# The first tile's rows are turned ahead of the last piece of the output projection, and the small products around the turning are taken out

## The chip, the cores and the metric

The kernel runs on the 8 cores of one Trainium2 chip. Each core computes one of the 8 sequences of the batch by itself; the cores exchange nothing. The metric is the device time in microseconds (us) of the slowest core.

## The reference

What each core computes, for one sequence of 320 rows (192 from a state-space table, 128 of text) by 512 columns, cut to what matters:

```
h = concat(ssm_rows, txt)                                   # 320 x 512
h = h + attention(layernorm(h)) @ Wo                        # the output projection
x = layernorm(h)                                            # feed-forward starts
x = x / rms(x) * 512**-0.5
s = 127 / max|x| (per row);  xq = round(x * s)              # -127..127
u = gelu((xq / s) @ (sign(w1) * mean|w1|).T + b1)           # 320 x 2048
u = the same norm and rounding on u (scale 2048**-0.5)
h = h + u @ (sign(w2) * mean|w2|).T + b2
```

## The kernel before

The 320 rows are three tiles in partitions: tiles 0 and 1 have 128 rows, tile 2 has 64. A matmul of tile 2 is issued as two halves of 64 output rows or columns, which run side by side in TensorE's array; the trace writes these as `128*64` (a 128 by 64 weight), the others as `128*128`. All f32 matmuls of the projection take two passes over their 512 columns, and the trace has a record for each pass.

Every engine follows a program that is written by hand; semaphores join them, and nothing is reordered by a scheduler. An instruction that waits holds up all that stands behind it on its engine. The part around the change is the seam between attention and the feed-forward, at the start of `feed_forward`:

- TensorE finishes the output projection with `project_heads` (L716). `(t, k)` is the part of tile t with the k-th quarter of the 512 attention columns. Tile 0 is done before the seam; (1,2), (1,3), (2,1), (2,2), (2,3) follow. A tile's last part, k = 3, raises `s_wo`.
- VectorE takes each tile up in program order: `residual` (L1223, waits for `s_wo`), `statistics` (L1227), `mean_and_variance` (L1231), for tile 0 also `center` (L1236), `largest_input` (L1240) and `first_quantise(0)` (L1251, raises `s_q1v`). In this order: `residual(1)`, `weights_mean(0)`, `statistics(1)`, `first_quantise(0)`, `mean_and_variance(1)`, `residual(2)`, `largest_input(1)`, `statistics(2)`, `mean_and_variance(2)`. So `largest_input(1)`, which belongs to tile 1, stands behind `residual(2)`, which waits for the last part of the projection.
- GpSimd makes each tile's scales from that (L1390, L1391, then from the largest value L1371, L1372, L1377), rounds tiles 1 and 2 (L1398, raises `s_q1`), adds the output bias to the residual of the three tiles (L1402 and L1408), and then makes the second layer's scales (L1412, L1413, L1377) and rounds the hidden values (L1420), tile after tile. `pool.wait_ge(s_ag, 2 * n + 2)` ahead of L1412 waits for tile n's sums of VectorE (L1273, L1275).
- TensorE's `turn_in(n)` transposes tile n's rounded rows by four products with an identity (L1495; tile 0 waits for `s_q1v`, tiles 1 and 2 for `s_q1`). ScalarE copies them to bf16 as `xq` (L1429), and `first_layer(n, q)` (L1508, L1512) multiplies them by 512 columns of the signs of w1 at a time. VectorE's `first_product` (L1259) and ScalarE's gelu follow. Tiles 1 and 2 are turned between parts of the first layer, after (0,2) and (1,0).
- `turn(n, q)` (L1522) transposes the rounded hidden values, ScalarE and VectorE copy them, and `second_layer` (L1536, L1541) ends the kernel, with `second_product` (L1298) and the store of the output.
- `keep_clock(products)` (L1489) issues products of the identity with itself into a bank of psH that is not yet in use. Nobody reads them.

Of the kernel before, what the change touches and what calls it, by code (L numbers as in the profile page):

```python
# [16 lines left out]
P = 128  # L17
# [3 lines left out]
NT = len(TILES)  # L21
# [5 lines left out]
KC = D // P  # L27
# [116 lines left out]
def state_space(nc, env, ssm_in, X, heads):  # L144

    with ExitStack() as ctx:  # L146
# [42 lines left out]
        BY_ACT, BY_DVE = (0, 1), (2, 3)  # L189
        CLOCK, EARLY = 2, 24  # L190
        sine_table = sb("sine_table", [P, 1])
# [290 lines left out]
        def _(pe):  # L482
# [21 lines left out]

            for _ in range(CLOCK):
                nc.tensor.matmul(psK[0].rearrange("p r t c -> p (r t c)")[:, 0:PART * BLOCKS], consts[:, 0:P], consts[:, 0:PART * BLOCKS], start=True, stop=True)
# [52 lines left out]
def project(nc, env, heads, X, signs):  # L559

    with ExitStack() as ctx:  # L561
# [18 lines left out]
        psT = [psE[k // 2][:, k % 2, 0:SEQ] for k in range(KC)]  # L580
        CLOCK = 8
        block = ctx.enter_context(nc.Block())
# [92 lines left out]
        def _(pe):  # L675
            pe.wait_ge(env["s_attn_w"], 64)

            for _ in range(CLOCK):
                nc.tensor.matmul(psV[:, 0].rearrange("p g d -> p (g d)"), ident, consts[:, 0:KV * DK], start=True, stop=True)
# [31 lines left out]
def project_heads(nc, env, k, done=None, tiles=range(NT)):  # L711

    for t in tiles:
        t0, r = TILES[t]
        for p0 in range(0, P, r):
            mm = nc.tensor.matmul(env["banks"][t][p0:p0 + r, :], env["att"][:, k, t0:t0 + r], env["wo"][:, k, :], start=(k == 0), stop=(k == KC - 1))  # L716
        if done is not None:
            mm.then_inc(done, 1)
# [415 lines left out]
def feed_forward(nc, env, signs, X, out):  # L1134
# [17 lines left out]
    OF_ROW = 1  # L1152
    BY_VECTOR = {(2, 1): (2, 3)}
    TURNED, TURNED_LAST = {(1, 3): (0, 1)}, ()
    CLOCK = (2, 2)

    AHEAD = [2, 3, 4, 4, 6, 7, 8, 10, 10, 10]
    HALF_ROWS = P // 2

# [1 line left out]
    with ExitStack() as ctx:  # L1161
        sb = lambda n, s, d=F32: ctx.enter_context(nc.sbuf_tensor(n, s, d))
        sem = lambda n: ctx.enter_context(nc.semaphore(n))
        ident, b1, b2, mv, numbers = env["consts"][:, 0:P], env["b1"], env["b2"], env["ln_mv"], env["numbers"]
# [14 lines left out]
        HRING = 4  # L1179
        psH = [ctx.enter_context(nc.psum_tensor(f"psH{i}", [P, 512], F32)) for i in range(HRING)]  # L1180
# [3 lines left out]
        s_wo = env["s_wo"]  # L1184
# [22 lines left out]
        @block.sync  # L1207
        def _(sp):
            for n, (t0, r) in enumerate(TILES):
                sp.wait_ge(s_y, n + 1)  # L1210
                for half in range(P // r):
                    c = OUT_COLUMNS[n]
                    sp.dma_start(out[t0:t0 + r, half * D // 2:half * D // 2 + c.stop], y[half * r:half * r + r, n, c]).then_inc(s_yst, 16)
            sp.wait_ge(s_yst, 16 * (NT + 1))
# [262 lines left out]
        @block.tensor  # L1477
        def _(pe):
            def bank(*what):

                u = number[what]
                if u >= RING:
                    pe.wait_ge(*copies[turns[u - RING]])
                return psG[u % RING]

            def keep_clock(products):

                for _ in range(products):
                    nc.tensor.matmul(psH[HRING - 1][:, 0:P], ident, ident, start=True, stop=True)  # L1489

            def turn_in(n):
                pe.wait_ge(s_q1, n) if n else pe.wait_ge(s_q1v, 1)
                o = bank("in", n, 0)
                for k in range(KC):
                    mm = nc.tensor.transpose(o[:, k, :], z[:, n, k * P:(k + 1) * P], ident)  # L1495
                mm.then_inc(s_turn, 1)

            def first_layer(n, q):

                u = FIRST[n] + q  # L1500
                if q == 0:
                    pe.wait_ge(*copies["in", n, 0])
                if u >= HRING:
                    pe.wait_ge(s_pre, u - HRING + 1)
                o = psH[u % HRING]
                for k in range(KC):
                    if n < NT - 1:
                        mm = nc.tensor.matmul(o[:, :], xq[:, n, k, :], signs.w1[:, k, q * 512:(q + 1) * 512], start=(k == 0), stop=(k == KC - 1))  # L1508
                    else:
                        for half in range(2):  # L1510
                            rows, c = slice(half * HALF_ROWS, (half + 1) * HALF_ROWS), half * INNER // 2 + q * 512
                            mm = nc.tensor.matmul(o[rows, :], xq[:, n, k, rows], signs.w1[:, k, c:c + 512], start=(k == 0), stop=(k == KC - 1))  # L1512
                mm.then_inc(s_f1, 1)

            def turn(n, q):
                if n == NT - 1 and q >= BY_POOL:
                    pe.wait_ge(s_q2v, q - BY_POOL + 1)
                else:
                    pe.wait_ge(s_q2, FIRST[n] + q + 1)
                o = bank("inner", n, q)  # L1520
                for c in range(KC):
                    mm = nc.tensor.transpose(o[:, c, :], g[:, n, (KC * q + c) * P:(KC * q + c + 1) * P], ident)  # L1522
                mm.then_inc(s_turn, 1)

            def second_layer(n, q):

                if n == 0 and q == 0:
                    pe.wait_ge(signs.s_sign, signs.CHUNKS)
                if q == 0:

                    pe.wait_ge(s_pre, LAST_USE[n] + 1) if n else pe.wait_ge(s_means, 2)
                pe.wait_ge(*copies["inner", n, q])
                last = KC * QUARTERS[n] - 1
                for c in range(KC * q, KC * q + KC):
                    if n < NT - 1:
                        mm = nc.tensor.matmul(psY[n][:, :], gq[:, n, c, :], signs.w2[:, c, :], start=(c == 0), stop=(c == last))  # L1536
                    else:
                        for half in range(2):
                            for part in range(2):
                                rows, w = slice(part * HALF_ROWS, (part + 1) * HALF_ROWS), signs.w2[:, half * IC // 2 + c, part * D // 2:(part + 1) * D // 2]  # L1540
                                mm = nc.tensor.matmul(psY[n][rows, 0:D // 2], gq[:, n, c, half * HALF_ROWS:(half + 1) * HALF_ROWS], w,  # L1541
                                                      start=(c == 0 and half == 0), stop=(c == last and half == 1))
                if q == QUARTERS[n] - 1:
                    mm.then_inc(s_f2, 1)

            def weights_mean(layer):

                pe.wait_ge(s_total, layer + 1)
                nc.tensor.matmul(psY[0][:, layer:layer + 1], numbers.ones[:, :], total[:, layer:layer + 1], start=True, stop=True).then_inc(s_mean, 1)

            weights_mean(0)

            for t, k in ((1, 2), (1, 3), (2, 1), (2, 2), (2, 3)):
                project_heads(nc, env, k, s_wo if k == KC - 1 else None, tiles=(t,))
            keep_clock(CLOCK[0])
            turn_in(0)
            keep_clock(CLOCK[1])
            for n in range(NT):
                for q in range(QUARTERS[n]):
                    first_layer(n, q)  # L1560
                    if n == 1 and q == 0:
                        weights_mean(1)

                    if (n, q) in TURN_IN:
                        turn_in(TURN_IN.index((n, q)) + 1)

            for u, part in enumerate(INNER_PARTS):
                for ahead in INNER_PARTS[AHEAD[u - 1] if u else 0:AHEAD[u]]:
                    turn(*ahead)
                second_layer(*part)  # L1570


def build(nc, ssm, txt, rope_in, consts_in, padding, wq, wk, wv, wo, w1, w2, b1, b2, out):
    with ExitStack() as ctx:
# [37 lines left out]
        with ExitStack() as of_heads:  # L1612
            heads.more(lambda n, s, d=F32: of_heads.enter_context(nc.sbuf_tensor(n, s, d)))
            project(nc, env, heads, X, signs)
            attention(nc, env, heads, X, signs)
        feed_forward(nc, env, signs, X, out)


# [15 lines left out]
```

## Time and profile before

| | us |
|---|---|
| median of 3 runs | 182.31 (182.27 to 182.73) |
| the profiled execution, its own time | 181.75 |
| its span on the slowest core, core 7 | 180.3 |
| the other cores' spans | 173.5 to 179.9 |
| busy on core 7: TensorE, VectorE, ScalarE, GpSimd | 127.7, 120.9, 118.0, 45.5 |

All times below are us from the start of the span of the core named (core 7 where none is). DVE is VectorE, ACT ScalarE, POOL GpSimd, PE TensorE's matmuls and PEld its weight loads. A row's matmul ends are modelled, so the start of one and the start of the next are a better measure of what a pass costs than its duration.

### The profile page before, as it was taken

The page shows a single profiled execution, that of the slowest core. Times are in us where ns is not written, and L with a number is a line of the kernel's source. Part 1 is how long each engine was busy: PE and PEld are TensorE (multiplying, and loading weights), DVE is VectorE, ACT ScalarE, POOL GpSimd, SP SyncE. Part 2 cuts the span into 40 slices and gives each one's busy share as a digit, 9 for nine tenths or more (in the row PEclk, how much of TensorE's full clock was granted, in tenths as well). Part 3 has the DMA queues.
Part 4 walks back from the last instruction along what each step waited for, and adds up shares of the span by engine and source line. Part 5 has one row for each costly group of instructions (what it writes and reads, how often), then busy time and mean ns, then how long its engine had stood idle before and what let it go on. Part 6 is the DMA issues. An engine that isn't in the chain of part 4 may idle for free. (4 is left out here: it accounts for less than half of the span.)

```text
span 180.3 us, 3291 instructions; the slowest of 8 cores (173.5 to 180.3 us)
## 1 busy us (share of the span) xinstructions
PE 127.7 (71%) x1180; PEld 76.1 (42%) x1180; DVE 120.9 (67%) x272; ACT 118.0 (65%) x261; POOL 45.5 (25%) x141
## 2 busy tenths in 40 slices
PE   0000000099856999539899998989998999999991
PEld 0000000099854567524455553434343354445570
DVE  2999999991175475418995597682528859988411
ACT  4999995394042869529664798666972847995430
POOL 1000000000005000001155154252300657997700
PEclk9999999999999988865888888888888888888888
DMA  5999992000009994739133333149600000000102
GB/s 101 258 327 316 229 218 64 0 4 4 4 10 249 290 333 161 158 79 217 12 119 121 116 123 117 21 140 324 160 4 0 0 0 0 0 2 0 62 0 87
DMA packets 7743, 19.97 MB, mean 111 GB/s; under 512 B 880, under 2 KB 3888, under 8 KB 7248
## 3 DMA queue, kind: packets, MB, share of 16 engines
q1 hardware_dynamic: 6576, 15.58, 32.5%
q10 hardware_dynamic: 1152, 4.19, 7.5%
q8 instruction: 9, 0.15, 0.3%
q14 instruction: 6, 0.05, 0.1%
HBM read 18.25 MB, written 1.47 MB: 109 GB/s over the span
## 5 line engine op out<-in xcount | busy, mean ns | idle before, releaser
L490 PE MATMUL psK<-ssm_phases,ssm_v 128*32 128x32 f32 x384 | 11.8, 283 | 36.5 <-ACT ssm_phases L277 36.5
L991 DVE TENSOR_REDUCE mx<-psP 128x2 f32<-128x512 f32 (+2 forms) x40 | 23.1, 604 | 13.4 <-PE psP L818 8.2
L490 PEld LDWEIGHTS psK<-ssm_phases,ssm_v 128*32 128x32 f32 x384 | 11.7, 195 | 36.5 <-issue 36.5
L958 ACT ACTIVATE prob<-psS 128x512 f32<-128x512 f32 x32 | 18.7, 604 | 9.3 <-PE psS L845 9.0
L1109 ACT ACTIVATE w_signs<-w_stage 128x1024 bf16<-128x1024 f32 x16 | 16.9, 1054 | 7.5 <-PEq L561 4.3
L1068 POOL TENSOR_SCALAR_AFFINE_SELECT prob<-prob 128x256 f32<-128x256 f32 x32 | 12.9, 407 | 19.8 <-ACT prob L958 19.1
L1115 ACT ACTIVATE w_stage<-w_stage 128x1024 f32<-128x1024 f32 x16 | 16.9, 1059 | 0.3
L716 PE MATMUL psP<-sb_wo,att 128*128 128x512 f32 (+1 forms) x32 | 14.1, 712 | 0.0
L635 POOL MEMSET ln_power<- 128x3 f32 x1 | 0.1, 100 | 51.7 <-POOLq L146 51.7
L277 ACT ACTIVATE ssm_phases<-ssm_w,consts 128x960 f32<-128x960 f32 (+2 forms) x8 | 7.3, 1000 | 5.2 <-DVE ssm_w L467 5.2
L869 PE MATMUL psW<-prob,heads_v 128*32 128x192 f32 (+1 forms) x128 | 10.1, 441 | 0.8 <-POOL prob L1068 0.8
L1059 POOL CAST mh<-mx 128x8 bf16<-128x8 f32 x8 | 1.5, 190 | 36.0 <-DVE mx L991 36.0
L845 PE MATMUL psS<-heads_q,heads_k 128*128 128x320 bf16 x32 | 10.5, 338 | 0.0
L1021 DVE RECIPROCAL rden<-psW 128x128 f32<-128x128 f32 (+1 forms) x8 | 8.9, 1137 | 2.0 <-PE psW L887 2.0
L700 PE MATMUL psE<-ln_zt,sb_wq 128*128 128x320 f32 x32 | 10.2, 485 | 0.0
L1508 PE MATMUL psH<-w_signs,xq 128*128 128x512 bf16 x32 | 8.9, 437 | 0.2 <-ACT xq L1429 0.2
L844 PE MATMUL psS<-heads_q,heads_k 128*128 128x192 bf16 x32 | 8.7, 272 | 0.3 <-ACT prob L958 0.3
L1450 ACT ACTIVATE gq<-psP 128x512 bf16<-128x512 f32 x8 | 4.6, 597 | 6.0 <-PE psP L1522 5.9
L700 PEld LDWEIGHTS psE<-ln_zt,sb_wq 128*128 128x128 f32 x32 | 6.7, 212 | 3.4 <-issue 0.5
L821 PE MATMUL psP<-heads_k,heads_q 128*128 128x256 bf16 x32 | 7.7, 333 | 0.0
L1438 ACT ACTIVATE g<-g 128x512 f32<-128x512 f32 x10 | 6.2, 624 | 2.2 <-DVE g L1259 2.2
L1012 DVE SCALAR_TENSOR_TENSOR den<-psW,consts,odd_den 128x320 f32<-128x320 f32 x4 | 2.2, 546 | 7.6 <-PE psW L879 4.3
(211 smaller groups left out, 321.9 us busy)
## 6 DMA issues: line engine op xcount, KB each, us to landing
w_stage<-in_w SPq DMA_DIRECT2D x8, 512.0 KB, 9.6
w_stage<-in_w ACTq DMA_DIRECT2D x8, 512.0 KB, 3.8
heads_q<-in_padding SPq DMA_DIRECT2D x1, 1920.0 KB, 21.8
sb_wq<-in_wq SPq DMA_DIRECT2D x1, 1024.0 KB, 9.1
sb_wo<-in_wo SPq DMA_DIRECT2D x1, 1024.0 KB, 15.0
b_rows<-in_b SPq DMA_DIRECT2D x1, 1024.0 KB, 6.6
rope<-in_rope SPq DMA_DIRECT2D x1, 640.0 KB, 6.6
q_rows<-rope_parts SPq DMA_DIRECT2D x4, 160.0 KB, 3.6
```

Source lines behind the costliest of these rows:

```text
L490: mm = nc.tensor.matmul(psK[b][j * STEP:(j + 1) * STEP, row - r0], V[:, part, :, h], apart[:, part, :, :, h], start=(part == 0), stop=(par ...
L700: mm = nc.tensor.matmul(psE[u % 2][:, eo, 0:SEQ], env[name][:, k, eo, c0:c0 + P], zT[:, k, :], start=(k == 0), stop=(k == KC - 1))
L716: mm = nc.tensor.matmul(env["banks"][t][p0:p0 + r, :], env["att"][:, k, t0:t0 + r], env["wo"][:, k, :], start=(k == 0), stop=(k == KC - 1))
L845: nc.tensor.matmul(o[:, LATER:512], kk[:, g, 0:P], q[:, head, :], start=False, stop=True, skip_group_check=True).then_inc(s_kk, 1)
L869: nc.tensor.matmul(o[32 * h:32 * h + 32, c], heads.v[:, part, g, :], prob[:, m % 2, GQ * odd + h, cols], start=(part == 0), stop=False, sk ...
L958: nc.scalar.activation(prob[:, (g // 2) % 2, i % (2 * GQ), :], o[:, :], ACT.Exp, scale=DK ** -0.5).then_inc(s_exp, 1)
L991: done(nc.vector.tensor_reduce(to, of, AX.X, ALU.max, negate=True), n)
L1021: nc.vector.reciprocal(rden[:, c], psW[1][:, c]).then_inc(s_rden, 1)
L1068: select(own, own, [[0, 2], [1, P]], ALU.is_ge, 0.0, base=0, channel_multiplier=-1).then_inc(s_keep, 1)
L1109: self.nc.scalar.activation(self.places[i], self.stage[:, i % self.RING, :], ACT.Sign).then_inc(self.s_sign, 1)
L1115: self.nc.scalar.activation(w, w, ACT.Abs, accum_out=self.sizes[:, i // half, i % half:i % half + 1]).then_inc(self.s_size, 1)
L1508: mm = nc.tensor.matmul(o[:, :], xq[:, n, k, :], signs.w1[:, k, q * 512:(q + 1) * 512], start=(k == 0), stop=(k == KC - 1))
```

## The change

`turn_in(0)` is issued between (2,2) and (2,3) of the projection instead of behind (2,3), and both groups of two identity products are gone.

```diff
-    CLOCK = (2, 2)
-
...
-            def keep_clock(products):
-
-                for _ in range(products):
-                    nc.tensor.matmul(psH[HRING - 1][:, 0:P], ident, ident, start=True, stop=True)
-
...
-            for t, k in ((1, 2), (1, 3), (2, 1), (2, 2), (2, 3)):
+            for t, k in ((1, 2), (1, 3), (2, 1), (2, 2)):
                 project_heads(nc, env, k, s_wo if k == KC - 1 else None, tiles=(t,))
-            keep_clock(CLOCK[0])
             turn_in(0)
-            keep_clock(CLOCK[1])
+            project_heads(nc, env, KC - 1, s_wo, tiles=(NT - 1,))
```

TensorE's program at the seam, before: from the mean of the weights' sizes (`w_total,ones`) over the projection (`sb_wo,att`; two instructions of 128 rows are (1,2) and (1,3), six of 64 rows are (2,1), (2,2) and (2,3)) to the first layer (`w_signs,xq`).

```order
 L1549 MATMUL psY<-w_total,ones 128x1
 L716 MATMUL psP<-sb_wo,att 128x512 x2
 L716 MATMUL psP<-sb_wo,att 64x512 x6
 L1489 MATMUL psH<-consts 128x128 x2
 L1495 MATMUL psP<-consts,ffn_rows 128x128 x4
 L1489 MATMUL psH<-consts 128x128 x2
 L1508 MATMUL psH<-w_signs,xq 128x512 x12
```

The same place in the changed kernel, where L1488 is the line of the transposes and L1501 that of the first layer:

```order
 L1542 MATMUL psY<-w_total,ones 128x1
 L716 MATMUL psP<-sb_wo,att 128x512 x2
 L716 MATMUL psP<-sb_wo,att 64x512 x4
 L1488 MATMUL psP<-consts,ffn_rows 128x128 x4
 L716 MATMUL psP<-sb_wo,att 64x512 x2
 L1501 MATMUL psH<-w_signs,xq 128x512 x12
```

The four transposes now stand ahead of the last two half matmuls, and the four identity products have gone. VectorE's program keeps its order; in the changed kernel it reads, from the residual of tile 1 to the first product of the first layer (L1221 is `residual`, L1249 `first_quantise`, L1238 `largest_input`, L1257 `first_product`):

```order
186 L1221 TENSOR_TENSOR X<-psP,X 128x512
187 L1306 TENSOR_SCALAR w_mean<-psY 128x1
188 L1225 BN_STATS ln_stats<-X 128x6
189 L1249 TENSOR_SCALAR ffn_rows<-ffn_rows,scales 128x512
190 L1229 BN_AGGR ln_mv<-ln_stats 128x2
191 L1221 TENSOR_TENSOR X<-psP,X 128x512
192 L1238 TENSOR_REDUCE largest<-ffn_rows 128x1
193 L1225 BN_STATS ln_stats<-X 128x6
194 L1229 BN_AGGR ln_mv<-ln_stats 128x2
195 L1257 SCALAR_TENSOR_TENSOR g<-psH,out_scale,b_rows 128x512
```

Nothing moved there: the second L1221 still waits for the last piece of the projection, and the first L1238 behind it is still tile 1's.

## Rows read from the trace of the kernel before

**Rows 1.** Cores: span, mean granted TensorE clock (share of 2.4 GHz)

```profile
core 2: 173.5 us, clock 0.970
core 7: 180.3 us, clock 0.866
```

**Rows 2.** Chain that ended last, core 7: start, us, what

```profile
145.92 0.54 PE psP L1495 x4
...
149.12 0.69 DVE largest L1240
...
153.34 2.47 POOL ffn_residual L1402 x2
...
159.55 1.42 PE psP L1522 x8
```

**Rows 3.** Timeline of GpSimd: start, us, what, [idle before, releaser]

```profile
146.66 0.24 POOL L1371 TENSOR_SCALAR scales<-largest 128x1 f32<-128x1 f32 x1 [1.44 <-DVE largest L1240]
...
150.51 0.24 POOL L1371 TENSOR_SCALAR scales<-largest 128x1 f32<-128x1 f32 x1
...
151.90 0.69 POOL L1398 TENSOR_SCALAR ffn_rows<-ffn_rows,scales 128x512 f32<-128x512 f32 x1
...
157.48 0.19 POOL L1412 TENSOR_TENSOR scales<-square_sum,number_sum_eps 128x1 f32<-128x1 f32 x1
```

**Rows 4.** Timeline of VectorE, core 7

```profile
143.46 0.49 DVE L1251 TENSOR_SCALAR ffn_rows<-ffn_rows,scales 128x512 f32<-128x512 f32 x1
...
145.22 0.69 DVE L1223 TENSOR_TENSOR X<-psP,X 128x512 f32<-128x512 f32 x1 [1.19 <-PE psP L716]
145.82 0.68 DVE L1240 TENSOR_REDUCE largest<-ffn_rows 128x1 f32<-128x512 f32 x1
...
147.14 0.18 DVE L1231 BATCH_NORM_AGGREGATE ln_mv<-ln_stats 128x2 f32<-128x6 f32 x1
...
155.19 0.75 DVE L1259 SCALAR_TENSOR_TENSOR g<-psH,out_scale,b_rows 128x512 f32<-128x512 f32 x1 [0.25 <-PE psH L1508]
...
156.51 0.15 DVE L1275 TENSOR_REDUCE square_sum<-square_sum_parts 128x1 f32<-128x4 f32 x1
```

**Rows 5.** Timeline of TensorE in narrow stretches, core 7; each row's start counts

```profile
141.16 1.39 PE L716 MATMUL psP<-sb_wo,att 128*128 128x512 f32 x3
141.79 1.28 PE L716 MATMUL psP<-sb_wo,att 128*64 128x512 f32 x4
...
143.41 1.23 PE L716 MATMUL psP<-sb_wo,att 128*64 128x512 f32 x4
...
144.47 0.71 PE L716 MATMUL psP<-sb_wo,att 128*64 128x512 f32 x2
145.10 0.82 PE L1489 MATMUL psH<-consts 128*128 128x128 f32 x4
145.75 0.70 PE L1495 MATMUL psP<-consts,ffn_rows 128*128 128x128 f32 x4
```

**Rows 6.** Timeline of ScalarE, core 7: the tile-1 centring ahead of the copy

```profile
144.07 0.72 ACT L1433 ACTIVATE ffn_rows<-X,ln_mv 128x512 f32<-128x512 f32 x1 [0.74 <-DVE ln_mv L1231]
```

**Rows 7.** Timeline of TensorE from the first layer on, core 7

```profile
147.14 3.33 PE L1508 MATMUL psH<-w_signs,xq 128*128 128x512 bf16 x12 [0.15 <-ACT xq L1429]
...
153.37 0.73 PE L1495 MATMUL psP<-consts,ffn_rows 128*128 128x128 f32 x4
...
158.77 0.70 PE L1512 MATMUL psH<-w_signs,xq 128*64 128x512 bf16 x4
```

**Rows 8.** Core 2: VectorE's rounding of tile 0, TensorE's last projection pass

```profile
139.86 0.49 DVE L1251 TENSOR_SCALAR ffn_rows<-ffn_rows,scales 128x512 f32<-128x512 f32 x1 [0.20 <-POOL scales L1377]
...
139.94 0.60 PE L716 MATMUL psP<-sb_wo,att 128*64 128x512 f32 x2
```

**Rows 9.** Stretch of core 7, TensorE: length, busy, clock, DMA share, GB/s

```profile
79.40:85.00 5.60, 5.60 (x30) 0.50 0.65 161
```

**Rows 10.** Stretch of core 2, same columns

```profile
150.00:155.00 5.00, 3.39 (x25) 1.00 0.00 0
```

## The prediction

> **What bounds the kernel now.** I read the view of the cores first. The metric is the slowest core's time, and that is core 7 with a mean granted clock of 0.866; core 2, at 0.970, is nearly 7 us ahead [rows 1]. So the change has to be priced on core 7. Its profiled execution took 181.75, the span of 180.3 and 1.45 around it; the median of the three runs is 182.31, which is 0.56 more. I work out a difference on the profiled execution and add it to the median.
>
> Second, the chain that ended last. Through the seam it runs over TensorE: the turning of tile 0 at 145.92, its copy, the first layer, then VectorE's `largest_input(2)` at 149.12, and from there GpSimd to the turning of the hidden values at 159.55 [rows 2]. Read like this it says that the first layer's start decides, and that whatever stands ahead of it is worth its full length.
>
> Third, the timelines of GpSimd and VectorE, because a chain is followed back through inferred releasers. `largest_input(2)` ended at 149.12 + 0.69 = 149.81, and its reader, L1371 of tile 2, began at 150.51 [rows 2, 3]. GpSimd was 0.70 too busy to take it: this link had slack. The real bound is GpSimd's own queue. It last stood idle for 1.44 before L1371 of tile 1 at 146.66, released by `largest_input(1)` [rows 3]. From there it has no idle time in its timeline until the hidden values of tile 0 are rounded: rows of tiles 1 and 2, residuals from 153.34 [rows 2], and L1412 at 157.48. L1412 also needs VectorE's sum, which started at 156.51 and took 0.15, so it was ready 0.82 before [rows 3, 4]. The first layer on TensorE was nearly over as well: its last two passes began at 158.77; a bf16 pass is at most 0.28 (twelve in 3.33), so it streamed until about 159.3, and the turning waited for GpSimd until 159.55 [rows 2, 7].
>
> What started GpSimd's queue? `largest_input(1)` at 145.82, which stands behind `residual(2)` at 145.22, for which VectorE idled 1.19 on the last pass of the projection [rows 4]. So what decides is when (2,3) of the projection ends, and not when the first layer begins.
>
> **The change part by part.**
>
> *The passes of TensorE.* Two passes of 64 columns of weights run from 143.41 to 144.47: 0.53 each. The change from 128*128 to 128*64 weights, 141.16 to 141.79, takes 0.63 for one pass, so 0.10 for the change of shape; 144.47 to 145.10, the change back, is 0.63 again. After a change the first load is not hidden: four identity passes of 128 columns from 145.10 to 145.75 take 0.65 where the four transposes take 0.54 in the chain, so 0.12 for a load of 128 columns; and the three passes from 141.79 to 143.41 take 1.62 instead of 1.58, so 0.05 for a load of 64 [rows 2, 5].
>
> *What now lies ahead of (2,3).* `turn_in(0)` stands between two 64-column pieces. It adds the transposes, 0.53, the change in, 0.10, its first load, 0.12, the change out, 0.10, and a load of 64, 0.05: 0.90. In absolute times: the last pass of (2,2) starts at 143.94 - 0.53 = 143.41; transposes from 144.04; (2,3) at 144.04 + 0.65 + 0.10 = 144.79; its second pass at 144.79 + 0.05 + 0.53 = 145.37, where it was 144.47 [rows 5]. Does the transpose have to wait for its rows? VectorE's rounding of tile 0 ended at 143.46 + 0.49 = 143.95 [rows 4], 0.09 before TensorE asks. Hidden, but barely.
>
> *What the removed products are worth.* Before, four passes of 128 columns lay on each side of the transposes, 1.2 together with a first load. Now (2,3) ends one pass after 145.37 and the first layer can follow at 145.37 + 0.63 = 146.00. The copy `xq` is ready: it took 147.14 - 145.75 = 1.39 from the first transpose to the first layer [rows 5, 7], which gives 144.16 + 1.39 = 145.55; ScalarE's centring of tile 1, 144.07 + 0.72, is over by then [rows 6]. So the first layer starts at 146.00 instead of 147.14, a gain of 1.14 on TensorE.
>
> *Where this gain goes.* VectorE is 0.90 later with `residual(2)`, `largest_input(1)` and, at 147.14 [rows 4], tile 2's mean: it is not free for a first product before about 148.1, while the product is there near 147.3. Then tile 2's turning: it needs GpSimd's rounding, 151.90 + 0.69 = 152.59 before, 153.49 now, where TensorE took it up at 153.37 [rows 3, 7]. TensorE so waits until about 153.5 and pays a load of 0.12: (1,1) comes 0.25 later than before. VectorE was waiting for just that part, 0.25 before 155.19 [rows 4]; its sum moves from 156.51 to about 156.8. By now nothing of the 1.14 is left, and still this is hidden, since GpSimd reaches L1412 only at 157.48 + 0.90 = 158.38.
>
> *What sets the end.* GpSimd's queue from 146.66 on moves by 0.90, with no idle stretch to absorb it; the turning at 159.55 moves to 160.45. From there on TensorE works nearly without a break to the end, and what feeds it (the copies, GpSimd's next tile) hangs on the same chain. No DMA moves; the stores come behind it. Sum: +0.90, a span of about 181.2, a time of 181.75 + 0.90 = 182.65 for such an execution, and 182.31 + 0.90 = **183.2** for the median.
>
> *Bounds.* Below: the four transposes alone, 0.53, if neither load nor change of shape cost anything here (182.84). Above: the transposes waiting for VectorE, as on a core at full clock. On core 2 the rounding ends at 139.86 + 0.49 = 140.35, and the second pass of (2,3) started at 139.94 [rows 8]. It would start at 140.40 + 0.12 + 0.44 + 0.10 + 0.05 + 0.43 = 141.54, so 1.60 late, with each pass 0.10 shorter than core 7's, as its record of 0.60 is against 0.71 [rows 5, 8]. I take 0.90, since core 7 sets the time and all its terms are from its own rows.
>
> On the weight loads, the rows show that a load of 128 columns was exposed after a change of shape. The Trainium skill (TensorE: Matmul & The Clock Gate, What a matmul computes and the table ahead of it) says that TensorE pulls LDWEIGHTS ahead of matmuls in flight; by it alone the loads vanish, and the sum would be about 0.7. The same notes (TensorEngine Tiling, Key Properties) say that changing the tiling mode drains TensorE, which speaks against putting 128-column work between 64-column pieces; by that rule the two changes stay in the sum, and the trace's 0.63 against 0.53 agrees with it.
>
> **The rivals.**
> *A. The printed chain is right* and the first layer's start decides: then the time falls by the 1.14, to 181.2. For it, only the chain's route. Against it: 0.70 of slack at 150.51 and 1.44 of idle time at 146.66 [rows 3]. It decides only if `largest_input(1)` did not have to wait for the last piece; VectorE's order says it does. 0.08.
> *B. Only the transposes count*, +0.5 to +0.6, 182.85. For it: changes of shape may overlap something in the new order. 0.10.
> *C. The queue absorbs it*, no change, 182.3: GpSimd's stretch shortens by as much as it starts later. I find no idle time in it for that. 0.04.
> *D. Full-clock cores set the time*: if in the runs timed the slowest core were one like core 2, +1.6, 183.9. Against it, the 7 us between the two kinds [rows 1]. 0.05.
> *E. The clock falls.* With the identity products gone TensorE waits about 0.5 before each of two turnings and about 0.9 before 160.45. From 79.4 core 7 had 0.50 for 5.6 us [rows 9], the 1.2 GHz level; such a stretch in the ending loses 5.6 x (1 - 0.50 / 0.866) = 2.4 us against the mean clock of [rows 1], which with the 0.90 gives 185.6. But core 2, busy for 3.39 of 5.00 from 150, kept 1.00 [rows 10]. 0.03.
>
> **How the numbers follow.** The forecast itself, +0.75 to +1.05, has 0.70. Its range is 183.0 to 183.4, widened by what three runs scatter. With B it has 0.80, so the range goes from 182.7 to 183.7. 0.3% of the time is 0.55, about what a measurement of this kernel tells from no change. Faster: A, 0.08. Same: C, half of B, and 0.06 of the forecast for scatter, 0.15. Slower: the rest, 0.77.
>
> **What would show it.** On the slow-clock cores: the second pass of (2,3) and VectorE's L1223 of tile 2 about 0.9 later, counted from the last 128*128 pass of the projection (before: 141.16 to 145.22, 4.06); the first layer 1.1 earlier; TensorE with new waits for GpSimd ahead of tiles 1 and 2; GpSimd without idle time from tile 1's L1371 to L1412; a wait of about 0.9 ahead of the first transpose of hidden values; the granted clock from the seam to the end as before. I am wrong if GpSimd has an idle stretch before L1412, or if the change of shape costs nothing.

## The result, and the profile after

The change makes the kernel slower. In 12 runs of each kernel, the median is 182.81 us with the change and 181.87 without it, 0.94 us or 0.52% more; the ratio is 1.0094, with an interval of 1.0051 to 1.0136. The medians here and below are over all runs, the ratios compare fast runs alone, in which neither die (cores 0 to 3 and 4 to 7) was over 1% behind the other and the time was within 1.5% of the kernel's fastest. The forecast was 183.2 (182.7 to 183.7), and slower with a chance of 0.77. It added 0.90 to 182.31, the median of the three runs that it had; the kernel before came out 0.44 lower in twelve runs, which is why 182.81 lies 0.4 under the forecast. That 0.94 and 0.90 agree within 0.04 is more than such runs can tell; the traces measure the difference as 0.84.

The runs scatter by some 2 us, because which cores get which clock, and how long each core takes to reach the seam, differ from run to run. The readings of the traces scatter far less if the clock is started at the seam. The first thing TensorE does in `feed_forward` is the product of the weights' sizes. In the kernel before, core 7 began it at:

```profile
139.20 0.43 PE L1549 MATMUL psY<-w_total,ones 128*128 128x1 f32 x2 [0.55 <-DVE w_total L1304]
```

Counted from there, the cores at the lower granted clock of one kernel agree within 0.06 us up to the turning of the hidden values and within 0.1 at the end. The table below, which all later readings use, is counted so. The cores of the changed kernel, span and mean granted clock:

```profile
core 2: 175.9 us, clock 0.957
core 3: 176.5 us, clock 0.967
...
core 7: 182.0 us, clock 0.863
```

Again a core at the lower clock is the slowest, and so it was in every other run of the changed kernel: the slowest core's mean granted clock was 0.856 to 0.872. TensorE of core 7, in narrow stretches where a start counts: the seam, the last two pieces of the projection with the transposes between them, and the first layer. Lines L1488, L1501 and L1515 are L1495, L1508 and L1522 of the kernel before.

```profile
140.05 0.43 PE L1542 MATMUL psY<-w_total,ones 128*128 128x1 f32 x2 [0.55 <-DVE w_total L1302]
...
144.26 0.71 PE L716 MATMUL psP<-sb_wo,att 128*64 128x512 f32 x2
144.90 0.62 PE L1488 MATMUL psP<-consts,ffn_rows 128*128 128x128 f32 x3
...
145.58 1.28 PE L716 MATMUL psP<-sb_wo,att 128*64 128x512 f32 x4
146.15 0.71 PE L716 MATMUL psP<-sb_wo,att 128*64 128x512 f32 x2
146.79 3.32 PE L1501 MATMUL psH<-w_signs,xq 128*128 128x512 bf16 x12
150.49 0.75 PE L1488 MATMUL psP<-consts,ffn_rows 128*128 128x128 f32 x4 [0.37 <-POOL ffn_rows L1396]
...
153.77 0.42 PE L1542 MATMUL psY<-w_total,ones 128*128 128x1 f32 x2 [0.20 <-DVE w_total L1302]
154.33 0.75 PE L1488 MATMUL psP<-consts,ffn_rows 128*128 128x128 f32 x4
...
161.25 1.42 PE L1515 MATMUL psP<-consts,g 128*128 128x128 f32 x8 [0.79 <-POOL g L1418]
```

The second pass of (2,3) starts at 146.15 - 140.05 = 6.10 from the seam, where it was 144.47 - 139.20 = 5.27 [rows 5]. So it is 0.83 later. The first layer starts at 6.74, where it was 7.94 [rows 7]: 1.20 earlier. And the turning of the hidden values is at 21.20, where it was 20.35 [rows 2]: 0.85 later, behind a new wait of 0.79 for GpSimd. The gain of 1.20 is gone, the loss of 0.84 is not.

Where the gain went shows beside the same two places before, the turning of tile 1 and the second product of the weights' sizes:

```profile
150.29 0.70 PE L1495 MATMUL psP<-consts,ffn_rows 128*128 128x128 f32 x4
...
153.08 0.43 PE L1549 MATMUL psY<-w_total,ones 128*128 128x1 f32 x2
```

From the seam, the turning of tile 1 came at 11.09 and comes at 10.44, 0.65 earlier; that product at 13.88 and 13.72, 0.16 earlier; the turning of tile 2 at 14.17 [rows 7] and 14.28, 0.11 later.

VectorE of core 7 shows the loss on its way: the residual of tile 2 (L1221), and behind it tile 1's largest value (L1238), then the first product of (1,1) (L1257) and the sum of tile 0 (L1273).

```profile
144.31 0.49 DVE L1249 TENSOR_SCALAR ffn_rows<-ffn_rows,scales 128x512 f32<-128x512 f32 x1
...
146.91 0.69 DVE L1221 TENSOR_TENSOR X<-psP,X 128x512 f32<-128x512 f32 x1 [2.02 <-PE psP L716]
147.51 0.68 DVE L1238 TENSOR_REDUCE largest<-ffn_rows 128x1 f32<-128x512 f32 x1
...
156.17 0.75 DVE L1257 SCALAR_TENSOR_TENSOR g<-psH,out_scale,b_rows 128x512 f32<-128x512 f32 x1 [0.55 <-PE psH L1501]
...
157.50 0.15 DVE L1273 TENSOR_REDUCE square_sum<-square_sum_parts 128x1 f32<-128x4 f32 x1
```

The wait on the last piece of the projection grew from 1.19 [rows 4] to 2.02, by 0.83. GpSimd of core 7 takes it up:

```profile
148.35 0.24 POOL L1369 TENSOR_SCALAR scales<-largest 128x1 f32<-128x1 f32 x1 [2.28 <-DVE largest L1238]
...
153.59 0.69 POOL L1396 TENSOR_SCALAR ffn_rows<-ffn_rows,scales 128x512 f32<-128x512 f32 x1
...
159.17 0.19 POOL L1410 TENSOR_TENSOR scales<-square_sum,number_sum_eps 128x1 f32<-128x1 f32 x1
```

Its idle time before tile 1's largest value grew from 1.44 [rows 3] to 2.28, by 0.84, and behind that row its timeline again has no idle time until the hidden values are rounded. This time the chain that ended last tells the same. Its pieces for the seam:

```profile
145.65 1.23 PE psP L716 x4
...
146.91 0.69 DVE X L1221
147.60 0.60 DVE largest L1238
...
148.35 0.25 POOL scales L1369
...
155.03 2.47 POOL ffn_residual L1400 x2
```

Before, the printed chain ran over the first layer [rows 2]; now it runs over the last piece of the projection, the residual and tile 1's largest value. From the residual on, the work on this road is the same in both kernels; all of it starts 0.84 later.

All readings, in us from the seam (`its scales` are those that GpSimd makes from the sum of tile 0), on the cores at the lower clock (a first-layer start differs by 0.26 on cores where one matmul record is missing; the value is that of the others):

| kernel | residual of tile 2 (VectorE) | largest of tile 1 (GpSimd) | first layer starts | sum of tile 0 (VectorE) | its scales (GpSimd) | hidden values turned | end |
|---|---|---|---|---|---|---|---|
| before | 6.02 | 7.46 | 7.94 | 17.31 | 18.28 | 20.36 | 41.1 |
| changed | 6.86 | 8.30 | 6.74 | 17.45 | 19.12 | 21.19 | 42.0 |
| products out, old order | 6.01 | 7.46 | 7.34 | 16.71 | 18.28 | 20.36 | 41.1 |
| new order, products kept | 6.86 | 8.30 | 7.92 | 17.44 | 19.12 | 21.19 | 41.95 |
| two products ahead of (2,3) | 7.39 | 8.83 | 7.28 | 17.98 | 19.65 | 21.73 | 42.5 |
| largest of tile 1 first | 6.22 | 6.46 | 7.93 | 17.30 | 17.72 | 20.19 | 41.0 |
| the change, largest first | 6.85 | 6.47 | 6.74 | 16.67 | 17.29 | 19.57 | 40.3 |
| products out, largest first | 6.22 | 6.47 | 7.34 | 16.71 | 17.29 | 19.61 | 40.4 |
| two more changes of shape | 6.40 | 7.84 | 8.31 | 17.68 | 18.67 | 20.75 | 41.5 |

### The profile page after: what moved, and what is told of

It reads as the page before. It is cut to its first block and busy times, and to the rows that moved or that the text cites. A ratio compares the mean times of both kernels' runs of the same rounds, so it can differ in the third digit from the quotient of the medians.

```text
span 182.0 us, 3275 instructions; the slowest of 8 cores (175.9 to 182.0 us)
## 1 busy us (share of the span) xinstructions
PE 127.3 (70%) x1172; PEld 74.7 (41%) x1172; DVE 120.9 (66%) x272; ACT 118.3 (65%) x261; POOL 45.5 (25%) x141
## 5 line engine op out<-in xcount | busy, mean ns | idle before, releaser
L1501 PE MATMUL psH<-w_signs,xq 128*128 128x512 bf16 x32 | 9.1, 437 | 0.1
L1262 DVE TENSOR_REDUCE largest_parts<-g 128x1 f32<-128x512 f32 x10 | 6.8, 677 | 1.5 <-ACT g L1436 1.5
```

## The experiments

**The products alone.** The order of the kernel before, without the four identity products.

```diff
-            keep_clock(CLOCK[0])
             turn_in(0)
-            keep_clock(CLOCK[1])
```

> The order of the kernel before, with all four identity products left out; their output is read by nobody, so the result is the same. Measured on the cores at the lower granted clock, from the start of the product of the weights' sizes at the seam: before 7.46 us to GpSimd's largest value of tile 1, 7.94 to the first layer, 20.36 to the turning of the hidden values, 41.1 to the end. Theory (GpSimd's queue, started by the residual of tile 2, sets the end): the first layer starts about 0.6 earlier, near 7.35, since one group of two and half the other lay ahead of it; GpSimd stays at 7.46, the turning at 20.3 to 20.36 and the end at 41.1, a ratio of 1.000. Rival (the printed chain, the first layer's start sets the end): the turning at 19.8, the end at 40.5, a ratio of 0.997. If the clock falls without the products, the granted clock from the seam on drops and the end comes later.

Measured: first layer at 7.34, GpSimd at 7.46, turning at 20.36, end at 41.1. The ratio was 0.9973 (0.9939 to 1.0006), which doesn't tell one from the other; the trace does. Core 0, the slowest, TensorE from the seam on:

```profile
138.52 0.43 PE L1549 MATMUL psY<-w_total,ones 128*128 128x1 f32 x2 [0.55 <-DVE w_total L1304]
...
144.42 0.75 PE L1495 MATMUL psP<-consts,ffn_rows 128*128 128x128 f32 x4
...
158.88 1.42 PE L1522 MATMUL psP<-consts,g 128*128 128x128 f32 x8 [0.69 <-POOL g L1420]
```

And its GpSimd:

```profile
145.97 0.24 POOL L1371 TENSOR_SCALAR scales<-largest 128x1 f32<-128x1 f32 x1 [1.44 <-DVE largest L1240]
...
156.81 0.19 POOL L1412 TENSOR_TENSOR scales<-square_sum,number_sum_eps 128x1 f32<-128x1 f32 x1
```

An earlier first layer of 0.60 came out as a wait of 0.69 for GpSimd, whose idle time is 1.44 as before. So rival A, the printed chain, is out. Nor did the clock fall. Two stretches of that core, from the seam on: length, busy time of TensorE, granted clock, DMA share, GB/s.

```profile
138.00:158.00 20.00, 18.79 (x80) 0.81 0.00 1
158.00:175.00 17.00, 15.96 (x98) 0.81 0.05 17
```

Core 7 of the kernel before, with the products, same columns:

```profile
139.00:176.00 37.00, 36.21 (x188) 0.81 0.02 9
```

**The order alone.** The new order, with the four products kept behind the last piece.

```diff
-            for t, k in ((1, 2), (1, 3), (2, 1), (2, 2), (2, 3)):
+            for t, k in ((1, 2), (1, 3), (2, 1), (2, 2)):
...
-            keep_clock(CLOCK[0])
             turn_in(0)
-            keep_clock(CLOCK[1])
+            project_heads(nc, env, KC - 1, s_wo, tiles=(NT - 1,))
+            keep_clock(CLOCK[0] + CLOCK[1])
```

> The order of the changed kernel, with all four identity products kept, behind the last piece of the projection and ahead of the first layer. Same measures on the cores at the lower clock. Theory: all of the loss comes from the transposes ahead of the last piece, so GpSimd's largest value of tile 1 is at 8.30 and the turning at 21.19, the end near 42.0, as with the change in full, although the first layer starts 1.1 later than there, near 7.85. Rival (the first layer's start sets the end): the end as before, 41.1, as the first layer starts where it did. Ratio by the theory 1.005, by the rival 1.000.

Measured: 8.30, 21.19 and 41.95, the change in full, with the first layer at 7.92, where it was before the change. GpSimd and then TensorE of core 5, the slowest, whose seam is at 139.97:

```profile
148.27 0.24 POOL L1371 TENSOR_SCALAR scales<-largest 128x1 f32<-128x1 f32 x1 [2.28 <-DVE largest L1240]
```

```profile
161.16 1.03 PE L1522 MATMUL psP<-consts,g 128*128 128x128 f32 x5 [0.78 <-POOL g L1420]
```

Four runs, median 182.58 against 181.48. The whole loss is the order's.

**The suspected cost made larger by a known amount.** Two identity products between the transposes and (2,3).

```diff
-            for t, k in ((1, 2), (1, 3), (2, 1), (2, 2), (2, 3)):
+            for t, k in ((1, 2), (1, 3), (2, 1), (2, 2)):
...
-            keep_clock(CLOCK[0])
             turn_in(0)
-            keep_clock(CLOCK[1])
+            keep_clock(CLOCK[0])
+            project_heads(nc, env, KC - 1, s_wo, tiles=(NT - 1,))
```

> The changed order, with two identity products (four passes of 128 columns, 0.53 us at the lower clock) put between the transposes and the last piece of the projection, so that the suspected cost is larger by a known amount. Theory: the residual of tile 2 and with it GpSimd's largest value of tile 1, the turning and the end move by 0.53 more than in the change: 8.83, 21.7 and 42.5; ratio to before 1.008. Rival (a fixed loss by a clash of another kind, or the first layer's start): the end stays near 42.0, or moves only if the first layer, here at about 7.3, does.

Measured: 8.83, 21.73 and 42.5, so 0.53 more of work there moves the residual, GpSimd, the turning and the end by 0.53 more. Here the first layer starts 0.66 earlier than before, and the end is 1.4 later. The median was 183.28 against 181.48; the ratio 1.0048 (1.0005 to 1.009) is lower than the theory's 1.008, which lies inside its interval. VectorE and then GpSimd of core 6, the wait on the last piece and what it holds up:

```profile
146.28 0.69 DVE L1223 TENSOR_TENSOR X<-psP,X 128x512 f32<-128x512 f32 x1 [2.56 <-PE psP L716]
146.89 0.68 DVE L1240 TENSOR_REDUCE largest<-ffn_rows 128x1 f32<-128x512 f32 x1
```

```profile
147.72 0.24 POOL L1371 TENSOR_SCALAR scales<-largest 128x1 f32<-128x1 f32 x1 [2.82 <-DVE largest L1240]
```

**The queue's start freed.** The kernel before, with one edit on VectorE.

```diff
-            residual(2)
             largest_input(1)
+            residual(2)
```

> The kernel before, with one edit on VectorE: the largest value of tile 1 is taken ahead of the residual of tile 2, so that it doesn't stand behind the last piece of the projection. Same measures. Theory: GpSimd's largest value of tile 1 comes about 1.0 earlier, 6.45 instead of 7.46, and its queue reaches the hidden values' scales about 1.0 earlier; but TensorE ends the first layer only at about 20.2, so the turning moves just from 20.36 to 20.2 and the end to 40.95; ratio 0.999. Rival (VectorE or the first layer sets the end): the same end within 0.1; rival (GpSimd's queue alone, with no second bound near): the end 1.0 earlier.

Measured: GpSimd's queue starts at 6.46, 1.00 earlier. Its scales for the hidden values come at 17.72, only 0.56 earlier, where I had expected about 1.0: I had left out that a queue that starts earlier meets the link that had slack. GpSimd now waits for tile 2's largest value, the one the printed chain of before ran through; the 0.70 of slack was used up. The turning is at 20.19, 0.17 earlier, since the first layer ends there. VectorE and then GpSimd of core 7:

```profile
144.72 0.69 DVE L1240 TENSOR_REDUCE largest<-ffn_rows 128x1 f32<-128x512 f32 x1 [0.79 <-ACT ffn_rows L1433]
145.32 0.68 DVE L1223 TENSOR_TENSOR X<-psP,X 128x512 f32<-128x512 f32 x1
```

```profile
145.56 0.24 POOL L1371 TENSOR_SCALAR scales<-largest 128x1 f32<-128x1 f32 x1 [0.45 <-DVE largest L1240]
...
149.85 0.24 POOL L1371 TENSOR_SCALAR scales<-largest 128x1 f32<-128x1 f32 x1 [0.53 <-DVE largest L1240]
```

The ratio, 0.9959 (0.9921 to 0.9997), is better than 0.10 to 0.17 us would give, a ratio of 0.999, which lies inside its interval; the median, 181.5, is that of the kernel before, 181.48.

**The change with its wait taken out.** The same edit on the changed kernel.

> The changed kernel, with VectorE taking the largest value of tile 1 ahead of the residual of tile 2. Same measures, on the cores at the lower clock, from the product of the weights' sizes. Theory: the residual of tile 2 is still late, 6.86, but GpSimd no longer waits for it: its largest value of tile 1 at 6.46, so its queue reaches the hidden values' scales near 17.3 instead of 18.28; the first layer starts at 6.74 and ends about 0.8 earlier than before, so both bounds have moved and the turning comes near 19.4, the end near 40.2, 0.9 below the kernel before; ratio 0.995. Rival (the late residual itself, with tile 2's statistics, sets the end): turning at 21.2, end at 42.0 as in the change.

Measured: the residual of tile 2 is as late as in the change, 6.85, and the end is at 40.3, 1.7 earlier than the change's and 0.8 earlier than before. Its ratio to the kernel before is 0.9938 (0.9913 to 0.9962), median 180.90 against 181.89. That the residual itself, or tile 2's statistics, cost the time is thereby out: what cost it was tile 1's largest value behind it. The expectation of 0.9 was 0.1 too much: of the first layer's 1.20 it had kept 0.8 at its end, and 0.6 was left. TensorE of core 6, the slowest, shows the bound that took over, without a wait for GpSimd ahead of the turning, and the two waits inside the first layer, for ScalarE's copy of tile 1 and for VectorE's total of the weights' sizes:

```profile
144.67 1.28 PE L716 MATMUL psP<-sb_wo,att 128*64 128x512 f32 x4
...
150.97 1.22 PE L1501 MATMUL psH<-w_signs,xq 128*128 128x512 bf16 x4 [0.18 <-ACT xq L1427]
152.39 0.42 PE L1542 MATMUL psY<-w_total,ones 128*128 128x1 f32 x2 [0.19 <-DVE w_total L1302]
...
158.71 1.27 PE L1515 MATMUL psP<-consts,g 128*128 128x128 f32 x8
```

**Two bounds moved together, in the old order.** Products out and the largest value of tile 1 first.

> The order of the kernel before without the identity products, and the largest value of tile 1 ahead of the residual of tile 2. Each edit alone gave nothing to 0.16 us. Theory of two bounds that stand close together (GpSimd's queue and the end of the first layer): together they give 0.7 to 0.75, since the first layer starts at 7.34 and ends 0.6 earlier than before, and GpSimd is there before it: turning near 19.6, end near 40.35; ratio 0.996. Rival (the two gains are each small and add): turning near 20.2, end near 40.95.

Measured: 19.61 and 40.4, 0.75 below the kernel before, where the two edits alone gave 0.00 and 0.17. Ratio 0.9945 (0.9906 to 0.9984), median 180.85 against 181.89. They don't add: each was covered by the other. This and the run ahead of it are 0.6% faster than the kernel before, alike within what can be measured; the order of the transposes then makes 0.04 in the trace. The first layer starts 0.60 later here than in the run ahead of it and ends only 0.04 later, as TensorE has no wait inside it here: in that run, on core 7, the waits cost 0.36 ahead of the copy's reader and 0.20 ahead of the product of the weights' sizes, counted from start to start.

**The change of shape by itself.** One piece of tile 1 moved between two of tile 2, with the same work.

```diff
-            for t, k in ((1, 2), (1, 3), (2, 1), (2, 2), (2, 3)):
+            for t, k in ((1, 2), (2, 1), (1, 3), (2, 2), (2, 3)):
```

> The kernel before with the pieces of the projection in the order (1,2), (2,1), (1,3), (2,2), (2,3): no more and no less work, but two more changes between 128-column and 64-column weights. It measures by itself what the changes of shape cost. Theory by the terms of the prediction (0.10 for each change, 0.12 and 0.05 for the first load after it): the residual of tile 2 at 6.39 instead of 6.02. By what the change's own trace leaves beside 0.53 of transposes, 0.31: 6.33. Rival (TensorE pulls the loads ahead and a change costs nothing): 6.02.

Measured: 6.40 instead of 6.02, 0.38 for two changes with their first loads, as the terms 0.10 + 0.12 + 0.10 + 0.05 say. TensorE of core 3, where the projection ends 145.89 - 139.62 = 6.27 after the seam; before, it was 145.10 - 139.20 = 5.90. The middle rows are narrow stretches where a start counts, the two passes of (1,3) and the two of (2,2):

```profile
139.62 0.43 PE L1549 MATMUL psY<-w_total,ones 128*128 128x1 f32 x2 [0.55 <-DVE w_total L1304]
...
142.36 0.81 PE L716 MATMUL psP<-sb_wo,att 128*128 128x512 f32 x1
143.00 0.70 PE L716 MATMUL psP<-sb_wo,att 128*128 128x512 f32 x1
143.63 0.75 PE L716 MATMUL psP<-sb_wo,att 128*64 128x512 f32 x2
144.21 0.70 PE L716 MATMUL psP<-sb_wo,att 128*64 128x512 f32 x2
...
145.89 0.82 PE L1489 MATMUL psH<-consts 128*128 128x128 f32 x4
```

The first pass of (1,3) takes 0.64 up to the start of the next, 0.11 of it the load; the second takes 0.63, 0.10 of it the change of shape; the first pass of (2,2) takes 0.58, 0.05 of it the load. GpSimd and the turning moved by the same 0.38, and the end by 0.4: a third size of the same lever. The first layer starts 0.37 later here too, so this run sizes the cost and doesn't tell GpSimd's road from the first layer's. Three runs, median 182.56 against 181.89.

## Why the prediction was right

- *What bounds the kernel.* Shown. GpSimd's queue, started by tile 1's largest value, set the turning: taking 0.60 of work from ahead of the first layer changed nothing (products alone), and each amount put ahead of (2,3) came out at the end (0.38, 0.84, 1.37). The slack of 0.70 at tile 2's largest value, read from two rows, was the step that told this from the printed chain. The lead of this bound is small: with the queue's start freed, the end of the first layer took over 0.17 earlier.
- *The sum.* 0.90 forecast, 0.84 measured. The mis-sized term is the first load of the transposes: I took 0.12 from the identity products. In the trace after, the transposes run from 144.90 to 145.58, 0.68, of which 0.53 is theirs and 0.10 the change of shape, which leaves 0.05. The transposes' loads are the shorter ones: on core 7 a load record of theirs took 0.16, one of the identity products 0.22. The changes of shape and the load of 64 columns were right, and measured again by themselves.
- *The first layer.* 1.14 earlier forecast, 1.20 measured, by the same 0.06.
- *Where the gain went.* The forecast had VectorE's lateness and a wait for GpSimd of about 0.5 ahead of each of two turnings. Of the 1.20, 0.55 went ahead of tile 1's turning, for GpSimd. Another 0.49 went between there and the product of the weights' sizes, in waits for ScalarE's copy `xq` and for VectorE's `w_total`, which the forecast did not name. The turning of tile 2, right behind GpSimd's rounding, took 0.27, so that it came 0.11 later. The wait ahead of the hidden values was 0.79 (0.9 forecast). VectorE's sum moved by 0.14, where I had 0.25: the load of 0.12 once more, and the 0.06 of the queue. None of this reached the end, since GpSimd was later still.
- *The transposes' rows just in time.* At the lower clock VectorE's rounding ended at 144.31 + 0.49 = 144.80, TensorE asked at about 144.89: the 0.09 of the forecast. Cores at full clock do wait. TensorE of core 3 after the change:

```profile
140.61 0.60 PE L716 MATMUL psP<-sb_wo,att 128*64 128x512 f32 x2
141.93 0.55 PE L1488 MATMUL psP<-consts,ffn_rows 128*128 128x128 f32 x3 [0.72 <-DVE ffn_rows L1249]
```

  On it the residual of tile 2 came 6.51 from the seam, where it had been 4.98: 1.53 later, 1.60 forecast as the upper bound. It doesn't show in the metric, as this core is 5.5 us ahead of the slowest.
- *The other rivals.* B, only the transposes count, is out by 0.84 against 0.53, and by the 0.38 of the changes of shape by themselves. C, the queue absorbs it, is out, as GpSimd's scales moved by the same 0.84 as its start. D, full-clock cores set the time, is out by the clocks of the slowest cores.
- *The clock.* It stayed at 0.81 from the seam on over all of TensorE's work, with and without the products, so in this place they keep nothing. Two stretches of core 7 after the change, same columns as above:

```profile
140.00:160.00 20.00, 19.18 (x78) 0.81 0.00 1
160.00:177.00 17.00, 15.85 (x94) 0.81 0.05 17
```

- *The rules.* In the run with two more changes of shape, the pass ahead of each change took 0.63 instead of 0.53. The Trainium skill (TensorEngine Tiling, Key Properties) says that a change of tiling mode drains TensorE; these 0.10 for each change agree. Behind each change an f32 load stayed exposed, 0.05 for 64 columns and for the transposes, 0.11 to 0.12 for the other 128 columns. By the pull-ahead of weight loads (the Trainium skill, TensorE: Matmul & The Clock Gate, What a matmul computes and the table ahead of it) the loads would have been free. The measurement decides: 0.05 each, twice in the 0.84, did not vanish here.
- *What is open.* The ratio of 1.0094 is 1.7 us, and what happens behind the seam accounts for 0.84. The interval begins at 0.9 us, the difference of the medians is 0.94, and the order alone gave 1.1 in four runs. I take the rest for scatter of where the clock falls on which core ahead of the seam. The two profiled executions show the like: they differ by 1.70 us, 183.45 against 181.75, of which core 7 lost 0.85 ahead of the seam, with the same instructions up to there, and 0.84 behind it. That the ratio's rest has this cause is argued, not shown.

## What to carry to other kernels

Before pricing what stands ahead of a product, ask which of its readers was too busy to take it: a reader that starts 0.7 us after its input was ready, as here, was held up by its own queue, and the printed chain may have gone the wrong way there. Then follow that queue back to its last idle time; what ended it is the thing to protect. Here it was one instruction of tile 1 in line behind a wait of tile 2, and with two bounds 0.2 us apart an edit of either alone gave 0.00 and 0.17 us, while both together gave 0.75 to 0.8 us. Time a small edit from a marker near it, when the runs scatter by more than the edit is worth.

## What the runs showed of the hardware

A change between 128-column and 64-column weights on TensorE cost 0.15 to 0.22 us with its first f32 load, at 0.81 of full clock, and 0.38 for a pair of them. Two groups of small products meant to keep the clock made no difference to it, in a stretch where TensorE was busy 18.79 of 20 us without them. With the program the same up to the seam, cores at the lower clock reached it 1.3 to 3.6 us apart in one execution, about as much as or more than anything tried here is worth. Cores changed to the lower clock in pairs, not a die at a time: in all 111 executions, of every kernel, cores 0 and 1, 2 and 3, 4 and 5, 6 and 7 had mean clocks on the same side of 0.9. In the profiled execution after the change cores 2 and 3 had 0.957 and 0.967, with cores 0 and 1 of the same die at 0.872 and 0.867.
